# A three-pass fp32 attention and gated FFN kernel on one core: last batch's second norm moved into later blocks, with operand splits and sums reordered

**Trace summary.** The page is one execution under the profiler, slowest core; times in us unless marked ns, Lnnn a source line. Parts: engine busy times, 40 slices in busy tenths (PEclk is TensorE's granted clock), DMA queues, the critical chain, the costliest instruction groups (busy, mean ns, idle before and its releaser), DMA issues. The chain is left out here.

```text
span 1538.5 us, 18965 instructions
## 1 busy us (share of the span) xinstructions
PE 1510.3 (98%) x7072; PEld 1194.7 (78%) x7072; DVE 1037.7 (67%) x1555; ACT 594.8 (39%) x933; POOL 319.8 (21%) x336
## 2 busy tenths in 40 slices
PE   9999999999999999999999999998999999999998
PEld 9955766666578888888888888886788788878887
DVE  5545455545578767887778877789755866677664
ACT  5633233323334433343434434335433643363221
POOL 1332222222222232023221142201420024200000
PEclk9999999999999999999999999999999999999999
DMA  9677767666643445225443154314544545474442
GB/s 364 244 240 232 244 192 240 209 208 212 217 178 116 158 164 178 71 101 174 166 160 107 65 186 158 121 51 190 171 130 137 204 129 190 149 286 165 165 167 107
DMA packets 102378, 267.19 MB, mean 174 GB/s; under 512 B 11792, under 2 KB 30352, under 8 KB 98448
## 3 DMA queue, kind: packets, MB, share of 16 engines
q1 hardware_dynamic: 57072, 169.50, 32.7%
q0 software_dynamic: 23424, 79.71, 14.6%
q10 hardware_dynamic: 21792, 16.78, 3.3%
HBM read 169.44 MB, written 96.50 MB: 173 GB/s over the span
## 5 line engine op out<-in xcount | busy, mean ns | idle before, releaser
L896 PE MATMUL ps_o<-v_hi,pt_hi 128*128 128x512 f32 x512 | 205.6, 402 | 1.2 <-DVE v_stage L1486 1.2
L896 PE MATMUL ps_s<-m_hi,x_hi 128*128 128x512 f32 x512 | 200.6, 392 | 0.4 <-DVE m_lo L1461 0.4
L898 PE MATMUL ps_o<-v_hi,pt_lo 128*128 128x512 f32 x512 | 200.1, 391 | 0.0
L898 PE MATMUL ps_s<-m_hi,x_lo 128*128 128x512 f32 x512 | 199.5, 390 | 0.0
L897 PE MATMUL ps_o<-v_lo,pt_hi 128*128 128x512 f32 x512 | 199.5, 390 | 0.0
L897 PE MATMUL ps_s<-m_lo,x_hi 128*128 128x512 f32 x512 | 199.3, 389 | 0.0
L1521 DVE TENSOR_TENSOR probs<-ps_s,sbias 128x512 f32<-128x512 f32 x64 | 44.2, 690 | 131.8 <-PE ps_s L898 94.0
L1199 ACT ACTIVATE pt_hi<-ps_t 128x512 fp32r<-128x512 f32 x64 | 38.1, 596 | 238.8 <-PE ps_t L997 238.8
L1585 DVE TENSOR_TENSOR l_lo<-l_raw,l_hi 128x512 fp32r<-128x512 f32 x168 | 128.7, 811 | 0.1
L896 PE MATMUL ps_o<-r_hi,l_hi 128*128 128x512 f32 x288 | 114.1, 396 | 11.9 <-DVE l_lo L1585 7.2
L1554 DVE SCALAR_TENSOR_TENSOR acc<-ps_o,tanh_g,acc 128x512 f32<-128x512 f32 x128 | 93.3, 746 | 38.9 <-PE ps_o L898 38.9
(11 more groups left out here) (185 smaller groups left out, 2947.3 us busy)
## 6 DMA issues: line engine op xcount, KB each, us to landing
v_scratch<-v_stage POOLq DMA_DIRECT2D x96, 256.0 KB, 5.6
m_raw<-m_scratch SPq DMA_DIRECT2D x12, 2048.0 KB, 8.8
v_raw<-v_scratch SPq DMA_DIRECT2D x12, 2048.0 KB, 9.5
m_scratch<-m_stage POOLq DMA_DIRECT2D x48, 384.0 KB, 5.7
r_raw<-r_scratch SPq DMA_DIRECT2D x18, 1024.0 KB, 8.6
wo_ring<-wo SPq DMA_DIRECT2D x32, 512.0 KB, 5.6
l_raw<-w SPq DMA_DIRECT2D x64, 256.0 KB, 3.5
wq_ring<-wq_t SPq DMA_DIRECT2D x24, 512.0 KB, 4.5
```

The source lines that it names most:

```text
L896: pe.matmul(ps, w_hi_ap, m_hi_ap, start=first, stop=False, skip_group_check=resumed)
L898: return pe.matmul(ps, w_lo_ap, m_hi_ap, start=False, stop=final, skip_group_check=resumed)
```

**Old kernel.**

| What | Value |
|---|---|
| Median of three runs (lowest, highest) | 1541.46 us (1541.09, 1544.28) |
| The profiled execution: own time, span | 1540.32 us, 1538.5 us |
| TensorE busy | 1510.3 us (98%) |
| VectorE, ScalarE, GpSimd busy | 1037.7 (67%), 594.8 (39%), 319.8 us (21%) |
| Mean granted TensorE clock of the span | 0.997 |
| DMA, mean | 174 GB/s |
| Starts of successive 128x512 matmuls in the attention steps (714.71, 714.93, 715.16 us) | 0.23 us apart |
| TensorE's wait for the sum of line 1697, once | 0.9 us |

**Reference program.**

```python
def attn(query, kv):                       # 32 heads of 128, 8 key/value groups
    q = (query @ Wq + bq).reshape(B, L, 8, 4, 128)
    k, v = jnp.split(kv @ Wkv + bkv, 2, axis=-1)       # (B, 64, 8, 128) each
    scores = jnp.einsum('blkgd,bmkd->bkglm', q, k) / sqrt(128)
    o = jnp.einsum('bkglm,bmkd->blkgd', softmax(scores), v)
    return o.reshape(B, L, 4096) @ Wo + bo

def ffn(x):                                # 1024 -> 2 x 1024 -> 1024
    x1, x2 = jnp.split(jnp.einsum('bsk,mk->bsm', x, w12) + b12, 2, axis=-1)
    return jnp.einsum('bsm,nm->bsn', silu(x1) * x2, w3) + b3

x = x + tanh(g_xattn) * attn(layernorm(x), ctx)
x = x + tanh(g_ffn) * ffn(layernorm(x))
```

**Change tried.** Statistics of the last batch's second norm leave the attention's final steps for block 1, `root` goes from block 0 to the end of block 1, `inverse_roots` from block 0 to block 2, the normalisation of tokens 0 and 2 from block 0 to block 2 and that of tokens 1 and 3 from the start of block 2's ScalarE program to the end of block 3's. The tokens' transposes follow products (2,4), (3,1), (4,2), (4,4) instead of (1,0), (1,2), (3,0), (3,2). The first block's left operands are split (hi) in one step, and right operands 0 and 3 are split earlier. At right-side changes ScalarE splits the "second" operand ahead of the silu, and VectorE makes the hidden units ahead of the "start" operand's split. In the last block the products run in the order 2, 3, 1, 5, 4 and the sums in 0, 2, 1.

```diff
--- before.py
+++ after.py
@@ -76,9 +76,10 @@
 
 ORDER = [(0, 0)]
 for _blk in range(BLOCKS):
-    ORDER += [(_blk, _j) for _j in range(1, PRODUCTS - 1)]
+    ORDER += [(_blk, _j) for _j in ((1, 2, 3, 4, 5) if _blk + 1 < BLOCKS else (2, 3, 1, 5, 4))]
     ORDER += [(_blk + 1, 0)] if _blk + 1 < BLOCKS else []
     ORDER += [(_blk, PRODUCTS - 1)]
+SUM_ORDER = [(0, 1, 2)] * (BLOCKS - 1) + [(0, 2, 1)]
 DONE = {_product: _n + 1 for _n, _product in enumerate(ORDER)}
 
 R_SPLIT = {(0, "start"): 4, (0, "first"): 5, (0, "late"): 6}
@@ -88,7 +89,8 @@
                     (GEN * _g - 1, "third"): 7 * _g + 4, (GEN * _g, "start"): 7 * _g + 5,
                     (GEN * _g, "first"): 7 * _g + 6})
 
-LATE_TOKENS = {(1, 0): 0, (1, 2): 2, (3, 0): 1, (3, 2): 3}
+LATE_TOKENS = {(2, 4): 0, (3, 1): 2, (4, 2): 1, (4, 4): 3}
+LATE_OUT = {(2, "second"): 0, (3, "first"): 2, (4, "first"): 1, (4, "second"): 3}
 
 
 
@@ -1060,7 +1062,7 @@
                 if j in (3, 4, 5):
                     pe.wait_ge(copied, 3 * blk + j - 2)
                 if j == 6:
-                    pe.wait_ge(sum_made, 3 * blk + 3)
+                    pe.wait_ge(sum_made, 3 * blk + SUM_ORDER[blk].index(2) + 1)
                 s, r = left_slot(blk, j), (PRODUCTS * gen + j) % R_SLOTS
                 for c in range(HC):
                     mm = three_pass(bank_of[:, :], l_hi[s][:, c, :], l_lo[s][:, c, :], r_hi[r][:, c, :],
@@ -1277,12 +1279,9 @@
                     normalise(ln1(soon[1]) if soon[0] == "L1" else ln2(soon[1]), soon[1], soon[2])
 
                 if n == NS - 3:
-                    for j in range(4):
+                    for j in range(PRODUCTS):
                         split_left_hi(0, j)
                 if n == NS - 2:
-                    for j in range(4, PRODUCTS):
-                        split_left_hi(0, j)
-                if n == NS - 1:
                     split_right_hi(0)
                 if n == NS:
                     split_right_hi(1)
@@ -1307,7 +1306,7 @@
 
             def silu(blk, k):
                 f = blk % GEN
-                act.wait_ge(sum_made, 3 * blk + k + 1)
+                act.wait_ge(sum_made, 3 * blk + SUM_ORDER[blk].index(k) + 1)
                 to = (c11_sb, c12_sb)[k]
                 nc.scalar.activation(to[:, :], to[:, :], ACT.Silu, bias=b12_sb[:, f:f + 1]).then_inc(silu_ready, 1)
 
@@ -1320,7 +1319,7 @@
             def store_out(blk, r):
                 b, t, half = out_tile(blk, r)
                 n = resid_number(blk, r)
-                act.wait_ge(out_made, n + 1)
+                act.wait_ge(out_made, 4 * (blk - 2 * GEN) + (SUM_ORDER[blk] + (3,)).index(r) + 1)
                 if blk > 2 * GEN:
                     act.wait_ge(out_stored[r], 16 * (blk - 2 * GEN))
                 act.dma_start(out_tiles[b, t, :, half * HALF:(half + 1) * HALF], resid[:, n % RES, :])\
@@ -1330,29 +1329,24 @@
             for blk in range(BLOCKS):
                 more = blk + 1 < BLOCKS
                 split_right_hi_at(blk, "start")
-                if blk == 0:
-                    root(last)
-                if blk == 2:
-                    normalise(last, BATCH - 1, 1)
-                    normalise(last, BATCH - 1, 3)
                 if 1 <= blk <= 2 * GEN:
                     store_hidden(blk - 1, 1)
                 if blk > 2 * GEN:
                     store_out(blk - 1, 2)
-                late = [t for (at_block, _), t in LATE_TOKENS.items() if at_block == blk]
-                if late:
-                    tokens_hi("L2", BATCH - 1, late[0])
                 copy_product(blk, 0)
                 if 1 <= blk <= 2 * GEN:
                     store_hidden(blk - 1, 0)
                 if blk > 2 * GEN:
                     store_out(blk - 1, 3)
+                if blk == 2:
+                    normalise(last, BATCH - 1, 0)
+                    normalise(last, BATCH - 1, 2)
                 if blk < 2 * GEN:
                     silu(blk, 0)
                 copy_product(blk, 1)
                 split_right_hi_at(blk, "first")
-                if late:
-                    tokens_hi("L2", BATCH - 1, late[1])
+                if (blk, "first") in LATE_OUT:
+                    tokens_hi("L2", BATCH - 1, LATE_OUT[blk, "first"])
                 if more and blk > 0:
                     split_left_hi(blk + 1, 0)
                     split_left_hi(blk + 1, 1)
@@ -1361,27 +1355,31 @@
                 if more and blk == 0:
                     split_left_hi(blk + 1, 0)
                     split_left_hi(blk + 1, 1)
-                if blk == 0:
-                    normalise(last, BATCH - 1, 0)
-                    normalise(last, BATCH - 1, 2)
                 split_right_hi_at(blk, "mixed")
                 if more:
                     split_left_hi(blk + 1, 2)
                     split_left_hi(blk + 1, 3)
+                split_right_hi_at(blk, "second")
                 if blk < 2 * GEN:
                     silu(blk, 1)
-                split_right_hi_at(blk, "second")
+                if (blk, "second") in LATE_OUT:
+                    tokens_hi("L2", BATCH - 1, LATE_OUT[blk, "second"])
                 if more:
                     split_left_hi(blk + 1, 4)
                     split_left_hi(blk + 1, 5)
                 split_right_hi_at(blk, "third")
                 if more:
                     split_left_hi(blk + 1, 6)
+                if blk == 1:
+                    root(last)
+                if blk == 3:
+                    normalise(last, BATCH - 1, 1)
+                    normalise(last, BATCH - 1, 3)
                 if blk >= 2 * GEN:
-                    store_out(blk, 0)
-                    store_out(blk, 1)
-            store_out(BLOCKS - 1, 2)
-            store_out(BLOCKS - 1, 3)
+                    for r in SUM_ORDER[blk][:2]:
+                        store_out(blk, r)
+            for r in SUM_ORDER[BLOCKS - 1][2:] + (3,):
+                store_out(BLOCKS - 1, r)
             for r in range(4):
                 act.wait_ge(out_stored[r], 16 * GEN)
 
@@ -1649,6 +1647,8 @@
                     split_m_lo(i + 1, 3)
                 if token_step(n) and token_step(n)[0] == "L1":
                     tokens_lo(*token_step(n)[1:])
+                if n == NS + 1:
+                    split_right_lo(3)
                 if n >= 2:
                     accumulate(n - 2, 0)
                     accumulate(n - 2, 1)
@@ -1661,7 +1661,7 @@
                     for tile_at in range(T):
                         first_stats(b + 1, tile_at)
                     variances(ln1(b + 1))
-                if n >= SG * T - T + 2 and (n - 2) % (SG * T) >= SG * T - T:
+                if SG * T - T + 2 <= n < NS and (n - 2) % (SG * T) >= SG * T - T and n - 2 < NS - T:
                     of, at_tile = divmod(n - 2, SG * T)
                     second_stats(of, at_tile - (SG * T - T))
                     if at_tile == SG * T - 1:
@@ -1675,13 +1675,10 @@
                 if n == NS - 2:
                     for j in range(4, PRODUCTS):
                         split_left_lo(0, j)
-                if n == NS - 1:
                     split_right_lo(0)
                 if n == NS:
                     split_right_lo(1)
                     split_right_lo(2)
-                if n == NS + 1:
-                    split_right_lo(3)
 
             def block_sum(blk, r):
 
@@ -1719,7 +1716,7 @@
             def output(blk, r):
                 n = resid_number(blk, r)
                 if r < 3:
-                    dve.wait_ge(sum_made, 3 * blk + r + 1)
+                    dve.wait_ge(sum_made, 3 * blk + SUM_ORDER[blk].index(r) + 1)
                     total = (c11_sb, c12_sb, c22_sb)[r]
                 else:
                     dve.wait_ge(product_done, DONE[blk, 6])
@@ -1732,16 +1729,16 @@
             for blk in range(BLOCKS):
                 more = blk + 1 < BLOCKS
                 hidden = blk < 2 * GEN
-                split_right_lo_at(blk, "start")
                 if 1 <= blk <= 2 * GEN:
                     hidden_units(blk - 1, 1)
                 if blk > 2 * GEN:
                     output(blk - 1, 3)
+                split_right_lo_at(blk, "start")
+                if blk == 2:
+                    inverse_roots(ln2(BATCH - 1))
                 block_sum(blk, 0)
                 if not hidden:
                     output(blk, 0)
-                if blk == 0:
-                    inverse_roots(ln2(BATCH - 1))
                 split_right_lo_at(blk, "first")
                 split_right_lo_at(blk, "late")
                 if more:
@@ -1749,17 +1746,19 @@
                     split_left_lo(blk + 1, 0)
                     split_left_lo(blk + 1, 1)
                 split_right_lo_at(blk, "mixed")
-                block_sum(blk, 1)
-                if not hidden:
-                    output(blk, 1)
-                if more:
-                    split_left_lo(blk + 1, 2)
-                split_right_lo_at(blk, "second")
-                block_sum(blk, 2)
+                if blk == 1:
```

(12 more changed lines are left out.)

**Forecast.** TensorE, busy 98% of the span, was taken to bound the kernel. Terms of 5.2 + 2 + 2.2 + 0.9 - 1.5 = 8.8 us won gave 1532.7 us, between 1528.5 and 1539.0.

**Effect.** Change in run time: -0.93%.

The kernel after takes 1527.96 us (median; 1525.83 to 1528.64) against 1541.33 us before: a ratio of 0.9907, 95% interval 0.9889 to 0.9924, so 13.4 us less. The miss of the range is small beside the 2.8 us between the fastest and the slowest execution; the miss of the gain is not.

A forecast was written before the change was run, and what follows sets the result against it.

The forecast's parts named there:

- Block 0: First left operand of block 1: moving normalisation and GpSimd's additions out of block 0 wins 5.2 of 7.2 us waiting.
- slow restart: From VectorE's split at 1076.47 to the hidden unit at 1086.11: 2 us of slow running after the wait also won.
- The right-side changes: Third sums at the two right-side changes: the split ahead of the silu takes some 2.2 of 3.8 us, won.
- What is given back: GpSimd's work falls on blocks 2 to 4: the 1.8 us copy wait stays, and 1.5 us of new waits come.
- The strongest case against: Blocks 2 and 4: a 7.2 us wait with 2 us restart comes twice, 18.4 us against 10.3 won: 1549.6 us.
- The order of the last block: Last block: its new order wins the 0.9 us of third-sum waiting behind line 1697.
- The statistics: Block 1: the moved statistics fit into VectorE's idle time, with no cost counted.

**Why the prediction had the direction right and the gain too small.**

**The main cause.** Two orders made most of the 13.4 us. TensorE waited less, and ran less at half rate, because GpSimd's two additions for the last batch's second norm no longer run beside VectorE's mixing in block 0, and because at the two right-side changes ScalarE's hi split of a right operand no longer stands behind a silu that waits for VectorE. With these two alone (the additions delayed, the split moved) the old kernel took 1530.49 us against 1541.92, a ratio of 0.9927 (0.9908 to 0.9945), and its FFN part was 10.9 us shorter of the 13.4 that the whole change won.

**Block 0: right, in mechanism and size.** The prediction read two mixing operations of 2.84 and 3.22 us as a stretch by GpSimd, and counted 5.2 us of a 7.2 us wait and 2 us of slow restart as won. The wait fell to 2.0 us, and the 2.2 us of matmuls 0.43 us apart are gone. With only the additions delayed the old kernel lost 4.7 us of that wait and, in the execution that was profiled, all of the slow restart; with the norm put back into the new kernel a wait of 7.1 us returned. The stretch from block 0's first matmul to product (0,6) is 8.96 us shorter in all; the rest is 0.8 us of two short delays that went, and 0.9 us of a token's transposes, which only moved to later blocks. The Trainium skill, page "SBUF — State Buffer", section "SBUF: two separate sides", describes an exclusive lock between the two engines, held for a whole instruction, which takes in a VectorE operation with two SBUF inputs. The traces agree: such operations ended 0.56 us behind GpSimd's addition, whether they had begun 1.83 us behind its start or, by the records, 0.30 us ahead of it. Another that began 0.30 us ahead, at 1069.86 us in the old kernel, took 0.69 us and was not held up; which of the two engines came first is not to be read off these records.

**The right-side changes: the term that was mis-sized.** This is the step that failed. The prediction took 2.2 us here, some 60% of the 3.8 us that TensorE waited for the third sums of blocks 7 and 15, a share that it did not work out. The measured term was 6.3 us (3.57 around the change at block 8, 2.75 around that at block 16), and these 4.1 us more are nearly all of the 4.6 us that the sum lacked. Its parts: 3.0 us of the 3.8 went; 0.5 us of the same waits went in blocks 6 and 14, which are on the other PSUM side and stood in another row of the waits; 0.66 us of a copy wait at block 16, which the prediction had not placed there; 1.7 us of half-rate matmuls behind the 1.83 us wait at block 7; and some 0.4 us of late starts just behind waits that are gone (0.31 us apart instead of 0.23). The prediction had counted a slow restart behind the longest wait only. With the second split put back behind the silu the new kernel took 1535.1 us and these blocks 5.9 us more, 1.7 of them at half rate; set ahead of the silu in the old kernel, beside the delayed additions, the same split took 2.6 us off them, without any half rate on either side. With VectorE's start split put back ahead of the hidden units its FFN part grew by 1.5 us, of which 0.65 and 0.64 are copy waits. So ScalarE's order carries most of this term, by an amount that hangs on the clock, and VectorE's a smaller part. The 1.7 us are the loosest part: in the profile of the old kernel with only the additions delayed no matmul in these blocks ran at half rate.

**What is given back: near in sum.** The prediction kept the 1.8 us copy wait behind stretched splits and added 1.5 us. The 1.85 us at block 2 became 1.72 at block 4 and 1.59 at block 5, behind four splits that took 8.03 and 6.50 us: 1.5 us more. Blocks 1 to 5 as a whole took 3.10 us longer; without the moved transposes that is 2.2 us, 0.7 over the prediction. These splits lay beside GpSimd's additions and its mixing of the tokens. That GpSimd is the cause of these two waits as well was read from the traces alone; no run moved that work away.

**The other side that did not come.** The strongest case against was a 7.2 us wait, twice, as the additions moved to blocks 2 and 4. In block 2 the first addition met a VectorE that was waiting for a load, and the second cost one operation 2.6 us, with no wait of TensorE; in block 4 the cost was the 1.7 us above. The same two additions cost TensorE some 5 us of waiting in block 0 and none in block 2.

**Smaller terms.** The order of the last block, predicted at 0.9 us, gave 1.2. The statistics did fit into VectorE's idle time in block 1, but for a wait of 0.16 us for that block's third sum.

**What to carry to other kernels.**

A wait of TensorE is to be priced with the matmuls behind it as well: here two waits of 7.2 and 1.8 us cost 2.2 and 1.7 us more at half rate, and the length of each group of seven products, held against its 19.04 us at full rate, shows it where the list of waits does not. Where an engine runs its instructions in program order, work whose inputs are ready belongs ahead of an instruction that waits for another engine: one hi split behind a silu held up a chain over three engines. And GpSimd's additions in SBUF belong, as here, beside times in which VectorE waits for loads or TensorE, not beside the operations that TensorE needs next.

**What was not expected of the hardware.**

A VectorE operation with one input in PSUM was not held up by GpSimd. In the old kernel with only the additions delayed, one took 0.75 us from 1079.78, beside an addition that ran from 1079.76 for 2.40 us; a mixing operation, with both inputs in SBUF, took 3.33 us instead of 0.69 beside such an addition in the new kernel.

The length of a wait alone did not decide whether the clock fell. It fell behind waits of 7.2, 1.83 and 2.59 us (the last in the new kernel with the split put back behind the silu), and stayed at the higher level behind waits of 1.96 us in the old kernel, 2.03 in the new one and 2.48 in the old one with the additions delayed.
